# Moving the first weighted sum of a batch from behind the second round of scores to ahead of it

## The chip, the core and the metric

The kernel runs on one core of a Trainium2 chip. The metric is the device time of one execution in microseconds (us). The engines of the core are TensorE (PE in the profile; PEld is its loading of weights), VectorE (DVE), ScalarE (ACT), GpSimd (POOL) and SyncE (SP, which here only issues transfers). Each works through its own list of instructions in order, and they wait for each other by semaphores.

## What is computed

A block of a transformer on `x` of 32 batches with 128 rows of 512 numbers: grouped-query attention (32 query heads of 16 numbers, 8 key and value heads) over a context of 128 rows, then a layer of 8 experts of which each row takes its best two. Both results are added to `x` with a gate. Cut to what matters:

```python
def attention(q, k, v):                      # q: 32 x 128 x 512; k = v: 32 x 128 x 128
    scores = einsum('bkgsd,bktd->bkgst', qh, kh) / 4
    weights = softmax(scores, axis=-1)
    return einsum('bkgst,bktd->bkgsd', weights, vh)

def experts(x):
    logits = tanh(xt @ Wg1.T) @ Wg2.T
    top_idx = top_k(logits, 2);  scores = softmax(top_logits), zero elsewhere
    h = silu(einsum('td,ehd->teh', xt, Wup) + bup)
    return einsum('te,teo->to', scores, einsum('teh,eoh->teo', h, Wdown) + bdown)

x = x + tanh(g_xattn) * attention(layernorm(x), ctx, ctx)
x = x + tanh(g_ffn) * experts(layernorm(x))
```

## The kernel before

The kernel has two phases. The first takes the 32 batches through attention, the second normalisation and the choice of experts. The second multiplies tiles of 128 rows by the weights of their expert and mixes the results. The change is in the first.

The first phase is a software pipeline that is written out by hand. Every engine has a function `step(s, u)`. In step `s` it works on up to eight batches at once, each at another stage: batch `b0 = s` is loaded, `b1 = s - 1` is normalised and transposed, `b2 = s - 2` has its scores computed for the maxima, `b3 = s - 3` and `b4 = s - 4` have their scores computed again, transposed, and exponentiated, `b4` gets its weighted sum of values, `b5 = s - 5` is normalised for the experts, `b6 = s - 6` goes through the gating, and `b7 = s - 7` gets its slots. There are 39 steps; steps 12 to 27 run in a loop of four steps a turn, the others are written out. A part of a step runs only if its batch exists (`valid`). Within a step the order on each engine is the order of the code.

On TensorE a step has four rounds, `scores(0)` to `scores(3)`. A round computes a quarter of the scores of `b2` into `s_ps` (L985), from which VectorE takes the maxima (`maxima`, L770, tile `nmax`). It also computes transposed scores into `st_ps` (L1008 and, for the subtraction of the maximum, L1016), from which ScalarE makes the exponentials (`exps`, L545, tile `probs`). In rounds 0 and 1 these are of `b4` (the second half of its heads), in rounds 2 and 3 of `b3` (the first half of its heads). There is one `s_ps` and one `st_ps`: round `j` must wait until the maximum of round `j - 1` was taken (`max_done`), and its L1008 until the exponential of the round before is done (`exp_done`).

Between the rounds lies the other work of TensorE:

- between rounds 0 and 1: the first gating product of `b6` (L1025) and the transposes of the maxima of `b3` (L1032), which wait for VectorE's `nm_parts` (L778, L780);
- between rounds 1 and 2: two products for the slots of `b7` (L1039, L1040), the second gating product of `b6` (L1044), and the weighted sum of the first half of the heads of `b4`;
- between rounds 2 and 3: the transposes of that sum (`rows_back`, L973), which wait for VectorE's `run` update (L808), the weighted sum of the second half, and the transposes of context and queries of `b1` (L1061, L1068);
- after round 3: transposes of `b5` (L1078) and `rows_back` of the second half.

A weighted sum (`weighted_sum`, L957 to L967) is four matmuls into the four quarters of `bank_a`; in the trace they are eight records of L964. It waits for both exponentials of its half of the heads, for the values, and for the copy of the sum before it out of `bank_a` (ScalarE, `o_out`, L552). For the first half of `b4` the exponentials were made in the step before, when that batch was `b3`.

ScalarE's order in a step: exponential of round 0, copy of the transposed maxima (L559), tanh of the gating (L563), exponential of round 1, copy of the first weighted sum, copy of the values, exponential of round 2, copies of keys and queries, copy of the second weighted sum, exponential of round 3, two more copies. VectorE's order has the four maxima with small routing and normalisation work between them; in steps 30 to 34 it also builds tables for the second phase after the last maximum.

Of the kernel before, what the change touches and what calls it, by code (L numbers as in the profile page):

```python
# [54 lines left out]
def valid(b, n=B):  # L55

    return not isinstance(b, int) or 0 <= b < n


def wait(eng, sem, value):  # L60

    if not isinstance(value, int) or value > 0:
        eng.wait_ge(sem, value)
# [34 lines left out]
def block_kernel(nc, x_d, ctx_d, gx_d, gf_d, wg1_d, wg2_d, w_d, bup_d, bdn_d, out_d):  # L98
# [5 lines left out]
    with top:  # L104
# [836 lines left out]
        def _(pe):  # L941
# [5 lines left out]
            def step(s, u):  # L947
# [3 lines left out]
                b4, p4_, r4 = s - O_OUT, (u - O_OUT) % 2, (u - O_OUT) % RING  # L951
# [5 lines left out]
                def weighted_sum(b, r, grp):  # L957

                    pe.wait_ge(exp_done[grp], 2 * b + 2)
                    pe.wait_ge(v_done, b + 1)  # L960
                    wait(pe, o_copied, 2 * b + grp)
                    for j in range(4):
                        k = 4 * grp + j
                        last = t_.matmul(bank_a[32 * j:32 * j + 32, :], v_aug[r][:, 32 * k:32 * k + 32],  # L964
                                         probs[:, k * G * S:(k + 1) * G * S], start=True, stop=True,
                                         tile_position=(0, 32 * j))
                    last.then_inc(pv_done, 1)  # L967
# [8 lines left out]
                def scores(j):  # L976

                    half, i = j // 2, j % 2
                    b, r, p = (b4, r4, p4_) if half == 0 else (b3, r3, p3_)
                    over = 1 - half  # L980

                    def part(gg):
                        for rr in range(2):
                            row, g_ = ROWS32 * (2 * half + rr), 2 * i + gg
                            last = t_.matmul(s_ps[:, HALF * rr + 2 * P * gg:HALF * rr + 2 * P * (gg + 1)],  # L985
                                             q_t[r2][row:row + ROWS32, P * g_:P * (g_ + 1)],
                                             k_t[r2][row:row + ROWS32, :], start=True, stop=True,
                                             tile_position=(row, 0))
                        return last

                    if valid(b2):
                        if j == 0:
                            pe.wait_ge(qt_copied, b2 + 1)
                            pe.wait_ge(kt_copied, 2 * b2 + 2)
                        wait(pe, max_done, 4 * b2 + j)
                        part(0)
                    if valid(b):
                        if i == 1:
                            pe.wait_ge(exp_done[over], 2 * b + 1)
                        elif over == 1:  # L1000
                            pe.wait_ge(exp_done[0], 2 * b + 2)
                        elif valid(b - 1):
                            pe.wait_ge(exp_done[1], 2 * b)
                        if over == 0 and i == 0:
                            pe.wait_ge(nmt_copied, b + 1)
                        for rr in range(2):
                            row = ROWS32 * (2 * over + rr)
                            t_.matmul(st_ps[:, HALF * rr:HALF * (rr + 1)],  # L1008
                                      k_t[r][row:row + ROWS32, P * i:P * (i + 1)],
                                      q_t[r][row:row + ROWS32, :], start=True, stop=False, tile_position=(row, 0))  # L1010
                    if valid(b2):
                        part(1).then_inc(s_done, 1)
                    if valid(b):
                        for rr in range(2):
                            row = ROWS32 * (2 * over + rr)
                            last = t_.matmul(st_ps[:, HALF * rr:HALF * (rr + 1)], pick[i][row:row + ROWS32, :],  # L1016
                                             nm_t[p][row:row + ROWS32, :], start=False, stop=True,
                                             tile_position=(row, 0))
                        last.then_inc(st_done[over], 1)
# [8 lines left out]
                if valid(b3):  # L1028
                    pe.wait_ge(nm_lo, b3 + 1)
                    pe.wait_ge(qt_copied, b2 + 1 if valid(b2) else B)  # L1030
                    for g_ in range(G):
                        last = t_.transpose(bank_q[:, :].bitcast(BF16)[:, P * g_:P * g_ + P],  # L1032
                                            nm_parts[:, P * g_:P * g_ + P], ident_b[:, :])
                    last.then_inc(nmt_done, 1)
                scores(1)
                if valid(b7):
                    pe.wait_ge(m12_done, b7 + 1)
# [4 lines left out]
                if valid(b6):  # L1042
                    pe.wait_ge(th_done, b6 + 1)
                    t_.matmul(bank_c[:, 0:E], th_sb[:, :], wg2[:, :], start=True, stop=True).then_inc(lg2_done, 1)  # L1044
                if valid(b4):
                    weighted_sum(b4, r4, 0)
                scores(2)
                if valid(b4):
                    if valid(b7):
# [30 lines left out]
                if valid(b4):  # L1080
                    pe.wait_ge(att_done, 2 * b4 + 1)
                    rows_back(b4, 1)

            pipeline(pe, step, STEPS, LOOP0, NA + O_SLOT, RING)
            pe.drain().then_inc(phase1_over, 1)
            pe.wait_ge(phase1_over, 4)
# [83 lines left out]
```

## Time and profile before

| | before |
|---|---|
| median of 3 runs | 760.75 us |
| lowest and highest | 758.91 and 760.9 us |
| the profiled execution, by the clock of the runs | 760.9 us |
| its span from first to last instruction | 759.1 us |
| busy: TensorE, its weight loads | 662.6 us (87%), 456.0 us (60%) |
| busy: VectorE, ScalarE, GpSimd | 555.8 (73%), 383.8 (51%), 295.9 us (39%) |
| granted clock of TensorE, mean | 0.96 |
| chain that ended last, by engine | TensorE 69%, VectorE 13%, transfers 7% |
| moved by DMA | 135.15 MB, 178 GB/s |

The shares are over the whole span, and the two phases differ, so they should be read only as a first hint. The stages must be read apart: the view of windows gives busy times for a stretch, the timeline gives single instructions in order of time. A row of the timeline has the start in us, the duration in us, the engine, the line and operation, the tiles, the count of merged instructions, and in brackets the idle time before it with what ended it. Durations of neighbouring matmuls overlap, as they are pipelined, so what a group of matmuls costs is the distance from its start to the start of what follows.

### The profile page before, as it was taken

To read this page: it belongs to the slowest core of one execution; us is meant where nothing else is said; L and a number is where in the kernel's file an instruction comes from. 1 tells how busy PE (TensorE), PEld (TensorE's weight loads), DVE (VectorE), ACT (ScalarE), POOL (GpSimd) and SP (SyncE) were. 2 spreads that over 40 slices of the span, in tenths; PEclk is the share of its full clock that TensorE was granted. 3 is DMA by queue.
4 is the path that set the end of the run, shared out by engine and by line. 5 is a ranking of instruction groups with operands and counts; after the bars stand their busy time and mean duration, and the time that the engine had idled before them with its cause. 6 is when DMAs were issued, how large, how long until landed. Compare 5 with 4: busy or idle time off the path is not lost.

```text
span 759.1 us, 17887 instructions
## 1 busy us (share of the span) xinstructions
PE 662.6 (87%) x5232; PEld 456.0 (60%) x5232; DVE 555.8 (73%) x1541; ACT 383.8 (51%) x706; POOL 295.9 (39%) x406
## 2 busy tenths in 40 slices
PE   3789999999999999998897799999999999798500
PEld 1445555555555555554543698889998998686400
DVE  3478888888888888888874467767666678687534
ACT  2267777777677777776653233333333334444300
POOL 4133555555564555554435200000000036677574
PEclk9999999999999999999998699999999999999955
DMA  4622444444344443443223844444455477999897
GB/s 148 229 79 87 138 152 146 132 151 149 133 141 137 149 136 132 154 147 115 98 85 131 305 159 142 152 149 146 156 178 182 154 236 238 356 355 341 283 375 244
DMA packets 67847, 135.15 MB, mean 178 GB/s; under 512 B 8640, under 2 KB 12736, under 8 KB 67520
## 3 DMA queue, kind: packets, MB, share of 16 engines
q1 hardware_dynamic: 46432, 81.28, 32.0%
q0 software_dynamic: 10240, 33.56, 12.6%
q10 hardware_dynamic: 11104, 19.42, 8.3%
q8 instruction: 37, 0.61, 0.3%
q14 instruction: 34, 0.28, 0.1%
HBM read 76.04 MB, written 58.20 MB: 177 GB/s over the span
## 4 chain that ended last, share of the span: by engine, by line
PE 69%; DVE 13%; DMA 7%; issue 5%; POOL 4%; ACT 1%; DVEq 0%; POOLq 0%; SPq 0%; ACTq 0%
PE s_ps L985 12%; PE bank_a L964 8%; DVE nmax L770 7%; PE st_ps L1008 7%; PE st_ps L1118 4%; PE st_ps L1119 4%; PE st_ps L1120 4%; PE s_ps L1102 4%; POOL y_late L514 3%; PE bank_b L973 3%; PE st_ps L1016 3%; DMA out<-r_in 2%; PE bank_c L1025 2%; PE bank_b L1131 2%; PE bank_q L1068 2%
## 5 line engine op out<-in xcount | busy, mean ns | idle before, releaser
L770 DVE TENSOR_REDUCE nmax<-s_ps 128x8 f32<-128x1024 f32 x128 | 156.5, 1222 | 62.6 <-PE s_ps L985 61.3
L985 PE MATMUL s_ps<-k_t,q_t 32*128 32x256 f32 x1024 | 151.8, 415 | 18.8 <-DVE nmax L770 15.1
L545 ACT ACTIVATE probs<-st_ps 128x1024 f32<-128x1024 f32 x128 | 131.1, 1024 | 69.2 <-PE st_ps L1016 65.7
L1008 PE MATMUL st_ps<-q_t,k_t 32*128 32x512 f32 x512 | 145.5, 644 | 0.3
L985 PEld LDWEIGHTS s_ps<-k_t,q_t 32*128 32x128 f32 x1024 | 92.2, 192 | 71.0 <-DVE nmax L770 49.5
L493 POOL DMA_INDIRECT y<-expert_out,rows_all x42 | 42.2, 1005 | 193.1 <-DMA expert_out<-y_sb 183.3
L1118 PE MATMUL st_ps<-w_hi,zh 128*128 x312 | 95.2, 305 | 0.7 <-DVE zl L891 0.7
L1119 PE MATMUL st_ps<-w_lo,zh 128*128 x312 | 88.3, 283 | 0.0
L1120 PE MATMUL st_ps<-w_hi,zl 128*128 x312 | 88.1, 283 | 0.0
L629 ACT ACTIVATE t_sb<-u_sb 128x256 f32<-128x256 f32 x78 | 32.6, 418 | 90.4 <-DVE u_sb L899 90.4
L470 POOL DMA_INDIRECT slots<-z,slot_i x64 | 64.3, 1005 | 16.4 <-issue 16.0
L964 PE MATMUL bank_a<-probs,v_aug 128*32 128x512 f32 x512 | 68.2, 605 | 0.0
L1118 PEld LDWEIGHTS st_ps<-w_hi,zh 128*128 128x128 f32 x312 | 59.9, 192 | 1.1 <-issue 1.1
L1119 PEld LDWEIGHTS st_ps<-w_lo,zh 128*128 128x128 f32 x312 | 60.1, 193 | 0.0
L1120 PEld LDWEIGHTS st_ps<-w_hi,zl 128*128 128x128 f32 x312 | 59.7, 191 | 0.0
L891 DVE TENSOR_TENSOR zl<-s_ps,zh 128x512 fp32r<-128x512 f32 x78 | 53.9, 691 | 7.0 <-ACT zh L616 2.6
L461 POOL TENSOR_TENSOR x_res<-x_res,z 128x512 f32<-128x512 f32 x32 | 40.5, 1266 | 25.0 <-DVE z L663 25.0
L1016 PE MATMUL st_ps<-nm_t,pick 32*128 32x512 bf16 x256 | 49.1, 376 | 0.0
L1102 PE MATMUL s_ps<-ident_f,z_s 128*128 128x128 f32 x312 | 48.1, 279 | 1.0 <-DVEq L870 0.9
L616 ACT ACTIVATE zh<-s_ps 128x512 fp32r<-128x512 f32 x78 | 46.3, 593 | 1.7 <-PE s_ps L1102 1.7
L552 ACT ACTIVATE o_sb<-bank_a 128x512 f32<-128x512 f32 x64 | 38.6, 602 | 16.1 <-PE bank_a L964 16.1
L1102 PEld LDWEIGHTS s_ps<-ident_f,z_s 128*128 128x128 f32 x312 | 39.3, 144 | 12.1 <-issue 1.3
(149 smaller groups left out, 1407.1 us busy)
## 6 DMA issues: line engine op xcount, KB each, us to landing
expert_out<-y_sb SPq DMA_DIRECT2D x78, 256.0 KB, 2.7
z_s<-slots ACTq DMA_DIRECT2D x74, 256.0 KB, 2.7
x_in<-in_x SPq DMA_DIRECT2D x32, 256.0 KB, 2.7
wst<-in_w SPq DMA_DIRECT2D x32, 256.0 KB, 2.6
x_res<-in_x SPq DMA_DIRECT2D x32, 256.0 KB, 2.8
x_scratch<-x_res SPq DMA_DIRECT2D x32, 256.0 KB, 2.0
r_in<-x_scratch SPq DMA_DIRECT2D x21, 256.0 KB, 5.7
out<-r_in SPq DMA_DIRECT2D x21, 256.0 KB, 5.4
```

The costliest lines, as they stand in the source:

```text
L470: g.indirect_dma_start(out=slots_d[int(split_at(b7))], out_offset=bass.IndirectOffsetOnAxis(ap=slot_i[q7][:, j:j + 1], axis=0), in_=z[q7][ ...
L545: a.activation(out, st_ps[:, :].rearrange("t (k n) -> t k n", k=2), ACT.Exp, scale=HD ** -0.5).then_inc(exp_done[half], 1)
L770: v.tensor_reduce(out, s_ps[:, :].rearrange("s (r g c t) -> s r g c t", r=2, g=2, c=2), X_AXIS, ALU.max, negate=True).then_inc(max_done, 1)
L891: v.tensor_tensor(zl[p][:, :], bank[p][:, :], zh[p][:, :].bitcast(F32), ALU.subtract).then_inc(zl_done, 1)
L964: last = t_.matmul(bank_a[32 * j:32 * j + 32, :], v_aug[r][:, 32 * k:32 * k + 32], probs[:, k * G * S:(k + 1) * G * S], start=True, stop=True,
L985: last = t_.matmul(s_ps[:, HALF * rr + 2 * P * gg:HALF * rr + 2 * P * (gg + 1)], q_t[r2][row:row + ROWS32, P * g_:P * (g_ + 1)], k_t[r2][r ...
L1008: t_.matmul(st_ps[:, HALF * rr:HALF * (rr + 1)], k_t[r][row:row + ROWS32, P * i:P * (i + 1)], q_t[r][row:row + ROWS32, :], start=True, sto ...
L1016: last = t_.matmul(st_ps[:, HALF * rr:HALF * (rr + 1)], pick[i][row:row + ROWS32, :], nm_t[p][row:row + ROWS32, :], start=False, stop=True ...
L1102: last = t_.transpose(bank[p][:, P * c:P * c + P], z_s[r][:, P * c:P * c + P], ident_f[:, :])
L1118: t_.matmul(o, zh[p][:, P * c:P * c + P], w_hi[:, cols], start=(c == 0), stop=False)
L1119: t_.matmul(o, zh[p][:, P * c:P * c + P], w_lo[:, cols], start=False, stop=False)
L1120: last = t_.matmul(o, zl[p][:, P * c:P * c + P], w_hi[:, cols], start=False, stop=(c == DC - 1))
```

## The change

In TensorE's `step`, the weighted sum of the first half of the heads of `b4` is issued ahead of `scores(1)` instead of ahead of `scores(2)`.

```diff
                     last.then_inc(nmt_done, 1)
+                if valid(b4):
+                    weighted_sum(b4, r4, 0)
                 scores(1)
                 if valid(b7):
...
                 if valid(b6):
                     pe.wait_ge(th_done, b6 + 1)
                     t_.matmul(bank_c[:, 0:E], th_sb[:, :], wg2[:, :], start=True, stop=True).then_inc(lg2_done, 1)
-                if valid(b4):
-                    weighted_sum(b4, r4, 0)
                 scores(2)
```

The lists of VectorE, ScalarE, GpSimd and SyncE are the same before and after. On TensorE, in one of the steps that are in steady state, this is the piece that differs (x3 means three more of the same; in brackets stand the semaphores on which the instruction waits):

```order
 L1032 MATMUL bank_q<-ident_b,nm_parts 128x128 x3
+L964 MATMUL bank_a<-probs,v_aug 32x512 [waits o_copied,v_done,exp_done0]
+L964 MATMUL bank_a<-probs,v_aug 32x512 x3
...
 L1016 MATMUL st_ps<-nm_t,pick 128x512 x2
-L1039 MATMUL bank_b<-m_0,before 128x8 [waits att_done,m12_done]
-L1040 MATMUL bank_b<-m_0,ones_b 128x8
-L1044 MATMUL bank_c<-wg,th_sb 128x8 [waits th_done]
-L964 MATMUL bank_a<-probs,v_aug 32x512 [waits o_copied,v_done,exp_done0]
-L964 MATMUL bank_a<-probs,v_aug 32x512 x3
+L1041 MATMUL bank_b<-m_0,before 128x8 [waits att_done,m12_done]
+L1042 MATMUL bank_b<-m_0,ones_b 128x8
+L1046 MATMUL bank_c<-wg,th_sb 128x8 [waits th_done]
```

The four matmuls of L964 moved over the round of scores that starts with a wait for `max_done`. The three small products kept their place and got new line numbers.

In step 34, where no scores for maxima are left, the rows on TensorE around the second round are these before:

```order
L1032 MATMUL bank_q<-ident_b,nm_parts 128x128 x3
L1008 MATMUL st_ps<-q_t,k_t 128x512 [waits exp_done1]
L1008 MATMUL st_ps<-q_t,k_t 128x512
L1016 MATMUL st_ps<-nm_t,pick 128x512 x2
L1039 MATMUL bank_b<-m_1,before 128x8 [waits att_done,m12_done]
L1040 MATMUL bank_b<-m_1,ones_b 128x8
L1044 MATMUL bank_c<-wg,th_sb 128x8 [waits th_done]
L964 MATMUL bank_a<-probs,v_aug 32x512 [waits o_copied,v_done,exp_done0]
L964 MATMUL bank_a<-probs,v_aug 32x512 x3
L1008 MATMUL st_ps<-q_t,k_t 128x512 [waits nmt_copied,exp_done1]
```

There, too, L964 goes behind the transposes of L1032, and the last row, which waits for the exponential of the round before (`exp_done1`), then follows the three small products.

## Rows read from the trace of the kernel before

**Rows 1.** Windows: start:end, length, then busy us of PE, PEld, DVE, ACT, POOL, granted clock.

```profile
84.15:350.61 266.46, 261.50 (x2416) 142.50 (x2416) 229.41 (x760) 191.77 (x323) 142.74 (x208) 1.00 0.44 144
40.00:50.00 10.00, 8.45 (x77) 4.03 (x76) 6.05 (x8) 7.22 (x12) 1.57 (x2) 1.00 0.30 85
```

**Rows 2.** Timeline of TensorE, the steady step 28.

```profile
316.03 0.48 PE L985 MATMUL s_ps<-k_t,q_t 32*128 32x256 f32 x2 [0.21 <-DVE nmax L770]
...
317.32 1.04 PE L1025 MATMUL bank_c<-z_t,wg 128*8 128x128 f32 x8
318.29 0.40 PE L1032 MATMUL bank_q<-ident_b,nm_parts 128*128 128x128 bf16 x4
318.66 0.48 PE L985 MATMUL s_ps<-k_t,q_t 32*128 32x256 f32 x2
...
320.40 1.06 PE L964 MATMUL bank_a<-probs,v_aug 128*32 128x512 f32 x8
321.40 0.48 PE L985 MATMUL s_ps<-k_t,q_t 32*128 32x256 f32 x2
...
324.96 0.48 PE L985 MATMUL s_ps<-k_t,q_t 32*128 32x256 f32 x2
...
327.56 0.48 PE L985 MATMUL s_ps<-k_t,q_t 32*128 32x256 f32 x2 [0.21 <-DVE nmax L770]
```

**Rows 3.** Timeline of VectorE, step 28.

```profile
317.39 1.22 DVE L770 TENSOR_REDUCE nmax<-s_ps 128x8 f32<-128x1024 f32 x1
...
319.89 1.22 DVE L770 TENSOR_REDUCE nmax<-s_ps 128x8 f32<-128x1024 f32 x1 [0.60 <-PE s_ps L985]
...
322.28 0.15 DVE L808 TENSOR_TENSOR run<-run,bank_b 128x8 f32<-128x8 f32 x1
```

**Rows 4.** Timeline of TensorE, steps 4 and 6, to the start of step 7.

```profile
38.77 0.48 PE L985 MATMUL s_ps<-k_t,q_t 32*128 32x256 f32 x2 [1.24 <-DVE nmax L770]
...
41.27 0.48 PE L985 MATMUL s_ps<-k_t,q_t 32*128 32x256 f32 x2 [0.81 <-DVE nmax L770]
...
61.28 0.48 PE L985 MATMUL s_ps<-k_t,q_t 32*128 32x256 f32 x2 [0.21 <-DVE nmax L770]
...
63.54 0.40 PE L1032 MATMUL bank_q<-ident_b,nm_parts 128*128 128x128 bf16 x4
63.87 0.48 PE L985 MATMUL s_ps<-k_t,q_t 32*128 32x256 f32 x2
...
66.37 0.48 PE L985 MATMUL s_ps<-k_t,q_t 32*128 32x256 f32 x2
66.48 0.70 PE L1008 MATMUL st_ps<-q_t,k_t 32*128 32x512 f32 x2
...
70.03 0.48 PE L985 MATMUL s_ps<-k_t,q_t 32*128 32x256 f32 x2
...
72.62 0.48 PE L985 MATMUL s_ps<-k_t,q_t 32*128 32x256 f32 x2 [0.21 <-DVE nmax L770]
```

**Rows 5.** Timeline of ScalarE, the exponential of round one in steps 28 and 34.

```profile
320.06 1.03 ACT L545 ACTIVATE probs<-st_ps 128x1024 f32<-128x1024 f32 x1 [0.59 <-PE st_ps L1016]
...
393.17 1.03 ACT L545 ACTIVATE probs<-st_ps 128x1024 f32<-128x1024 f32 x1 [0.53 <-PE st_ps L1016]
```

**Rows 6.** Timeline of TensorE, steps 31 and 34.

```profile
350.61 0.48 PE L985 MATMUL s_ps<-k_t,q_t 32*128 32x256 f32 x2 [0.21 <-DVE nmax L770]
...
353.98 0.40 PE L1032 MATMUL bank_q<-ident_b,nm_parts 128*128 128x128 bf16 x4 [1.05 <-DVE nm_parts L780]
355.04 0.48 PE L985 MATMUL s_ps<-k_t,q_t 32*128 32x256 f32 x2 [0.66 <-DVE nmax L770]
...
394.51 1.13 PE L1008 MATMUL st_ps<-q_t,k_t 32*128 32x512 f32 x4
```

**Rows 7.** Timeline of VectorE where the loop turns, ahead of step 16's first maximum.

```profile
177.78 0.23 DVE L778 CAST nm_parts<-nmax 128x32 bf16<-128x32 f32 x1 [0.29 <-issue]
```

## The prediction, made before the changed kernel ran

> **What bounds the kernel now.** The span has two phases: attention and routing up to about 410 us, expert tiles after it. Only the first contains the moved matmuls, so I first asked which engine sets its pace. The view of windows [rows 1] gives, from the start of pipeline step 8 to that of step 31, 261.5 us of TensorE work in 266.5 us, at a granted clock of 1.00 (the 2.4 GHz level); VectorE has 229.4, ScalarE 191.8. So TensorE is nearly full, and a change of its order can gain at most the 5 us that it idles there, and can lose whatever idle time it opens.
>
> Then the timeline of one steady step (step 28) on TensorE [rows 2]. The step has four rounds of scores, and each must wait until VectorE has reduced the one before, because all write the same tile s_ps. Call the starts of the first score matmul of the rounds s0 to s3. They are 316.03, 318.66, 321.40, 324.96, and the next s0 is 327.56. The gaps are 2.63, 2.74, 3.56 and 2.60, together 11.53 us a step. What lies in the gaps besides the 1.29 us of a round (316.03 to 317.32): gating and the transpose of the maxima between s0 and s1, the small routing matmuls and the first weighted sum between s1 and s2, everything else after s2.
>
> The reader should now ask how short a gap can be when TensorE has nothing to fill it with. The early steps answer [rows 4]. In step 4 there is no gating matmul yet: TensorE sat idle 0.81 us before s1 (at 41.27), and the gap was 2.50 us. In step 6 (the gap 63.87 to 66.37) it was 2.50 again. I take **2.50 us as the shortest round trip** score, maximum, score. It is made of 1.23 us until the reduction starts, 1.22 us of reduction, and about 0.06 us back to TensorE (318.66, 319.89, its 1.22 us) [rows 2, 3].
>
> **The change: what moves.** One group of four matmuls (eight records, L964) goes from the gap s1 to s2 into the gap s0 to s1. It costs 1.00 us of TensorE (320.40 to 321.40) [rows 2]. No other engine's order changes, no DMA moves, and no wait is added that is not long satisfied: its probabilities are from the step before, and so is the copy that frees bank_a.
>
> **Gap s0 to s1 grows.** TensorE's own work there is 1.29 of scores, 0.97 of gating (317.32 to 318.29) and 0.33 of transposes. The 0.33 is read in step 6 (63.54 to 63.87) [rows 4], where s1 came 0.14 us after the end of the maximum; in the steady step it is 0.37 [rows 2]. That is 2.59 us, and with the moved group 3.59. Before, the gap was 2.63, since VectorE had a backlog: it started the maximum at 317.39 and TensorE's s1 came 0.05 us after that ended. So only about 0.04 us of the moved 1.00 falls into an existing wait: +0.96 us.
>
> **Gap s1 to s2 shrinks, but only to the round trip.** Without the group TensorE has 1.74 us of work there (2.74 less 1.00), which is less than 2.50. So the gap becomes 2.50 and TensorE idles 0.76 us: -0.24 us. Next to the maximum another wait ends there: the transposed scores of round two need the exponential of round one. That starts 1.40 us after s1 and takes 1.03 [rows 2, 5], so it ends 2.43 after s1. In step 6 the matmul that waits for it started at 66.48, 0.11 after s2 at 66.37 [rows 4], where it otherwise follows after 0.01. So round two takes 0.10 longer, and s2 to s3 is 3.66 us (66.37 to 70.03) instead of 3.56: +0.10. Together s1 to s3 goes from 6.30 to 6.16 us: -0.14 us.
>
> **Gap s3 to s0.** It was 2.60 and stays at 2.59 (70.03 to 72.62) [rows 4]. It could be 2.50 if the 0.09 us of extra latency after an idle TensorE does not occur; I keep 2.59 because that is what the undisturbed steps show.
>
> **The new step** is 3.59 + 6.16 + 2.59 = **12.34 us**. What becomes late next: VectorE's whole order shifts with s1. It starts the maximum of round two at most 2.73 us after that of round one (319.89 to about 322.62), that is 3.96 after s1, and s3 needs it only at 6.16. Its `run` update ended 322.43, 3.77 after s1 [rows 3]; the transposes of the attention output wait for it and would now run at 2.50 + 1.38 = 3.88 after s1. That is covered by 0.11 us, against a handover of 0.05 to 0.15, so it may cost up to 0.04 us a step; I take 0 and keep 0.04 for the range.
>
> **The sum over the steps.**
> - Steps 7 to 30 are 24 steps. They took 72.62 to 350.61 [rows 4, 6], 278.0 us. The mean of 11.58 is above 11.53 because at the loop's turn VectorE loses some time (0.29 us in one of these) [rows 7]; in the new order that hides behind the moved group, since VectorE is no longer last before s1. New: 24 x 12.34 = 296.2 us. **+18.2 us**.
> - Step 6: it already has the 6.16 us and no small wait to fill. **+1.0 us**.
> - Steps 4 and 5: the idle 0.81 before s1 takes up most. TensorE would be ready 1.29 + 0.33 + 1.00 = 2.62 us after s0, and the gap was 2.50. **+0.2 us** for both.
> - Steps 31 to 33: VectorE builds routing tables, so TensorE waited 1.05 us for the maxima's parts and 0.66 us before s1 (355.04) [rows 6]. Transposes from 353.98, 0.33 and 1.00 more give 355.31: +0.27, less 0.14, three times. **+0.4 us**.
> - Step 34 has no score rounds but the same order. The exponential that ran from 393.17 for 1.03 us comes 1.00 later, ends 395.20, and the matmuls that stood at 394.51 wait for it until about 395.29 [rows 5, 6]. **+0.8 us**. Step 35 is of the same kind with fewer matmuls; no row shows it, between 0 and 1.0 us, I take **0.4**.
>
> Sum: 18.2 + 1.0 + 0.2 + 0.4 + 0.8 + 0.4 = 21.0 us. The profiled execution took 760.9 us by the clock of the runs (span 759.1, 1.8 around it), 0.15 above the median of 760.75. Forecast **781.9 us**. The second phase is only shifted.
>
> **Rivals.**
>
> *The group hides (the other side: faster).* TensorE's records may cover waits, as matmul ends are modelled. In the steady step s1 comes 0.05 us after the end of a maximum, which is what a waiting engine looks like. If the whole 1.00 us fell into such a hidden wait, s0 to s1 would stay and only the -0.14 would remain: 27 steps (7 to 33) x 0.14 = 3.8 us, 757.1 us. It decides from the point at which more than 0.86 us of hidden wait exists per step. Against it: step 4 shows the true wait, 0.81 us, without gating; step 6 has the 0.97 us of gating in the same place and its gap is 2.59, so the gating used the wait up and 0.09 more [rows 4]. Room in steady steps is then a few hundredths. 3%.
> The Trainium skill (Perfetto Trace Analysis, Identifying the Most-Contended Engine) warns that the busy share of matmuls does not tell how near TensorE is to its limit, and names the share of weight loads instead. Weight loads are 142.5 of 266.5 us here, 53% [rows 1]; read as free room, they would speak for this rival and its 757.1 us, and the steps 4 and 6 speak against reading them so.
>
> *No change.* If the round trip were shorter than 1.74 us, TensorE's work alone would set s1 to s2, and the 1.00 us would only change places: 761 us. Against it, no gap before a waiting s1 or s2 is under 2.50 [rows 4]. That the change doesn't do what it says (the order on TensorE is otherwise) I can exclude by the order of instructions. 4%.
>
> *More is lost.* (a) The exponential or the `run` update comes later than by the handovers that I used, and each of the 24 steps loses another 0.3 us: 789 us, 6%. (b) TensorE idles more and its granted clock falls. From 40 to 50 us it worked 8.45 of 10 us and kept 1.00 [rows 1]; the new step would have about 11.3 of 12.34 us, more than that. At 0.9 of the clock, 11.3 us of work would take 1.25 us more a step, 30 us, 812 us. 3%.
>
> **How the numbers follow.** The forecast has 84%. Low end: s3 to s0 at 2.50 (24 x 0.09 = 2.2) and no late exponential (24 x 0.10 = 2.4) give 777.3, and the runs of before lay up to 2.0 under the profiled one: 775.3. High end: s1 to s3 stays at 6.30 (27 x 0.14 = 3.8) and the `run` update costs 0.04 (1.0): 786.7. The range 775.3 to 787.0 leaves out the rivals, 16%. Slower by over 0.3% (2.3 us, about what a measurement of this kernel can tell from no change): forecast and *more is lost*, 93%. Same 4%, faster 3%.
>
> **What the profile of the changed kernel would show.** Right: s0 to s1 about 3.59, s1 to s2 2.50 with an idle TensorE of some 0.76 us before s2, released by the maximum; s2 to s3 3.66; a step of 12.3; VectorE's idle before the maximum of round one up from 0.60 to about 1.5 us; the granted clock at 1.00 until 400 us; the second phase of equal length. Wrong: s0 to s1 under 3.4 (a hidden wait), or s1 to s2 under 2.4 (a shorter round trip), or a wait before the matmuls at L973.

## The result, and the profile after

| | before | after |
|---|---|---|
| median (lowest to highest) | 760.83 us (758.91 to 762.45, 4 runs) | 781.51 us (778.14 to 788.87, 4 runs) |
| the profiled execution, its span | 760.9, 759.1 us | 787.2, 785.5 us |
| ratio of after to before, 95% interval | | 1.029 [1.021, 1.037] |

The change made the kernel slower by 2.9%. The forecast was 781.9 us, the range 775.3 to 787.0. The traced execution of after took 787.2 us, 5.7 over the median; where those microseconds lie is told below. Medians are over all executions; ratios leave out those that took over 1.5% longer than the fastest of the same kernel.

The page of the kernel after: its engines' busy times, and from the costliest groups VectorE's maxima and TensorE's scores, with the idle time before them and what ended it.

```profile
PE 669.8 (85%) x5232; PEld 457.4 (58%) x5232; DVE 553.6 (70%) x1541; ACT 379.9 (48%) x706; POOL 294.7 (38%) x406
...
L770 DVE TENSOR_REDUCE nmax<-s_ps 128x8 f32<-128x1024 f32 x128 | 156.3, 1221 | 90.6 <-PE s_ps L985 87.1
L985 PE MATMUL s_ps<-k_t,q_t 32*128 32x256 f32 x1024 | 152.9, 416 | 38.3 <-DVE nmax L770 33.6
```

The counts of instructions are the same and so is the work. TensorE's recorded busy time grew by 7.2 us (from 662.6, with ends of matmuls that are modelled), its idle time by 19.2 (from 96.5 to 115.7): what grew is mainly waiting. On the page of before, TensorE was idle 18.8 us ahead of its scores (15.1 of them ended by a maximum), and VectorE 62.6 us ahead of its maxima. Now it is 38.3 (33.6) and 90.6 us. Each engine waits more for the other, which is the picture of a chain that has lost its filling, not of an engine with more to do.

The timeline of TensorE, step 28 of the kernel after (the step of [rows 2]):

```profile
339.71 0.49 PE L985 MATMUL s_ps<-k_t,q_t 32*128 32x256 f32 x2 [0.21 <-issue]
...
341.04 1.04 PE L1025 MATMUL bank_c<-z_t,wg 128*8 128x128 f32 x8
342.01 0.40 PE L1032 MATMUL bank_q<-ident_b,nm_parts 128*128 128x128 bf16 x4
342.34 1.07 PE L964 MATMUL bank_a<-probs,v_aug 128*32 128x512 f32 x8
343.34 0.48 PE L985 MATMUL s_ps<-k_t,q_t 32*128 32x256 f32 x2
...
345.84 0.48 PE L985 MATMUL s_ps<-k_t,q_t 32*128 32x256 f32 x2 [0.69 <-DVE nmax L770]
345.95 0.70 PE L1008 MATMUL st_ps<-q_t,k_t 32*128 32x512 f32 x2
...
349.50 0.49 PE L985 MATMUL s_ps<-k_t,q_t 32*128 32x256 f32 x2
...
352.09 0.48 PE L985 MATMUL s_ps<-k_t,q_t 32*128 32x256 f32 x2 [0.21 <-DVE nmax L770]
```

The reader should take the differences of the starts of L985. The gaps s0 to s1, s1 to s2, s2 to s3 and s3 to s0 are 3.63, 2.50, 3.66 and 2.59 us, 12.38 together; in step 30 and in steps 6 and 7 the first is 3.58 and the step 12.34. Forecast were 3.59, 2.50, 3.66, 2.59 and 12.34. Ahead of s2 stands the new wait, 0.69 us, ended by the maximum, and L1008 follows s2 by 0.11 us, as in step 6 of before [rows 4], since it waits for the exponential.

VectorE in the same step (timeline of the kernel after, to be held against [rows 3]):

```profile
344.56 1.22 DVE L770 TENSOR_REDUCE nmax<-s_ps 128x8 f32<-128x1024 f32 x1 [1.59 <-PE s_ps L985]
...
346.96 0.15 DVE L808 TENSOR_TENSOR run<-run,bank_b 128x8 f32<-128x8 f32 x1
```

Its idle time before this maximum was 0.60 us and is 1.59. The `run` update ends 3.77 us after s1 (347.11 less 343.34), and the transposes at L973 that wait for it began at 347.22: covered, as the forecast took it, with nothing added.

Step 31, where VectorE's tables set the pace (timeline of TensorE of the kernel after, against [rows 6]):

```profile
376.78 0.48 PE L985 MATMUL s_ps<-k_t,q_t 32*128 32x256 f32 x2 [0.21 <-DVE nmax L770]
...
380.16 0.40 PE L1032 MATMUL bank_q<-ident_b,nm_parts 128*128 128x128 bf16 x4 [1.05 <-DVE nm_parts L780]
380.49 1.07 PE L964 MATMUL bank_a<-probs,v_aug 128*32 128x512 f32 x8
381.48 0.49 PE L985 MATMUL s_ps<-k_t,q_t 32*128 32x256 f32 x2
```

The wait of 1.05 us for the maxima's parts is unchanged, and the moved group now fills the 0.66 us that TensorE waited before s1. The gap is 4.70 instead of 4.43: +0.27, the forecast number.

What does not fit is in the loop. Timelines of the kernel after, the turn from step 13 to 14: first ScalarE's exponential of round three, then TensorE.

```profile
160.42 1.02 ACT L545 ACTIVATE probs<-st_ps 128x1024 f32<-128x1024 f32 x1 [0.99 <-PE st_ps L1016]
```

```profile
159.14 0.38 PE L1016 MATMUL st_ps<-nm_t,pick 32*128 32x512 bf16 x2
...
160.66 0.70 PE L985 MATMUL s_ps<-k_t,q_t 32*128 32x256 f32 x4
161.50 0.70 PE L1008 MATMUL st_ps<-q_t,k_t 32*128 32x512 f32 x2
```

The scores on which this exponential waits ended at 159.52 (159.14 and its 0.38), but it started at 160.42, 0.9 us late. L1008 of the next round needs it and stands 0.84 us behind its s0, and the gap s0 to s1 becomes 4.41 us. Eight exponentials of steps 11 to 26, all of round three, started 0.89 to 0.94 us after the end of their last scores.

VectorE was late, too. Its maximum of round three in step 14 (timelines of VectorE, then TensorE, of the kernel after):

```profile
172.78 1.23 DVE L770 TENSOR_REDUCE nmax<-s_ps 128x8 f32<-128x1024 f32 x1 [1.13 <-PE s_ps L985]
```

```profile
171.98 0.38 PE L985 MATMUL s_ps<-k_t,q_t 32*128 32x256 f32 x2
```

Its scores ended at 172.36 (171.98 and 0.38), and it started 0.42 us later; in the other steps this maximum starts 0.09 us behind them. Ten maxima of round three in steps 11 to 26 started 0.34 to 0.42 us behind their scores, six of them in steps in which the exponential was late as well. The 16 steps that begin with step 11 took 204.5 us instead of 16 x 12.34 = 197.4: an excess of 7.0 us that the sum of the forecast does not have. Against the third trace of the same kernel, below, where these steps took 197.1, about 4.4 us more lie in the gaps s0 to s1 (the exponentials) and 2.9 in the gaps s3 to s0 (the maxima).

### The profile page after: what moved, and what is told of

Read it like the earlier page. It is cut to its first block, busy times and chain, and to the rows that moved or that the text cites. A ratio compares the mean times of both kernels' runs of the same rounds, so it can differ in the third digit from the quotient of the medians.

```text
span 785.5 us, 17887 instructions
## 1 busy us (share of the span) xinstructions
PE 669.8 (85%) x5232; PEld 457.4 (58%) x5232; DVE 553.6 (70%) x1541; ACT 379.9 (48%) x706; POOL 294.7 (38%) x406
## 4 chain that ended last, share of the span: by engine, by line
PE 71%; DVE 12%; POOL 5%; issue 5%; DMA 4%; ACT 1%; another core or an unknown queue 0%; ACTq 0%; DVEq 0%; POOLq 0%; SPq 0%
PE s_ps L985 12%; DVE nmax L770 8%; PE bank_a L964 8%; PE st_ps L1008 7%; PE st_ps L1118 4%; PE st_ps L1120 4%; PE st_ps L1119 4%; PE s_ps L1102 4%; PE bank_c L1025 3%; PE bank_b L973 3%; PE st_ps L1016 3%; POOL y_late L514 2%; PE bank_c L1131 2%; PE bank_b L1131 2%; PE bank_b L1132 2%
## 5 line engine op out<-in xcount | busy, mean ns | idle before, releaser
L770 DVE TENSOR_REDUCE nmax<-s_ps 128x8 f32<-128x1024 f32 x128 | 156.3, 1221 | 90.6 <-PE s_ps L985 87.1
L985 PE MATMUL s_ps<-k_t,q_t 32*128 32x256 f32 x1024 | 152.9, 416 | 38.3 <-DVE nmax L770 33.6
L1008 PE MATMUL st_ps<-q_t,k_t 32*128 32x512 f32 x512 | 145.3, 642 | 1.1 <-ACT probs L545 0.7
L985 PEld LDWEIGHTS s_ps<-k_t,q_t 32*128 32x128 f32 x1024 | 91.5, 192 | 88.6 <-DVE nmax L770 44.1
L964 PE MATMUL bank_a<-probs,v_aug 128*32 128x512 f32 x512 | 68.4, 605 | 0.0
L885 DVE TENSOR_TENSOR hl<-bank_q,hh 128x256 fp32r<-128x256 f32 x39 | 16.6, 424 | 38.7 <-ACT hh L611 35.3
```

The lines of the kernel that those rows point to most:

```text
L770: v.tensor_reduce(out, s_ps[:, :].rearrange("s (r g c t) -> s r g c t", r=2, g=2, c=2), X_AXIS, ALU.max, negate=True).then_inc(max_done, 1)
L1008: t_.matmul(st_ps[:, HALF * rr:HALF * (rr + 1)], k_t[r][row:row + ROWS32, P * i:P * (i + 1)], q_t[r][row:row + ROWS32, :], start=True, sto ...
```

## The experiments

Theory: between two rounds lies at least the round trip of 2.50 us. TensorE's work in a gap costs nothing up to that and all of its time above it. The sum was moved into a gap that was full and out of one that it had filled above the round trip. Rivals: the cost is the move itself (place or waits), TensorE's work alone sets the pace, or the loop makes the cost.

**Without the loop.** In both kernels the 39 steps of the first phase were written out:

```diff
-    with eng.Fori(0, (last - first) // unroll) as i:
-        for u in range(unroll):
-            step(i * unroll + (first + u), (first + u) % unroll)
-    for s in range(last, steps):
+    for s in range(first, steps):
         step(s, s % unroll)
```

Expected of the kernel before in this form:

> The kernel before with all 39 steps of the first phase written out, no loop. Open question: in the trace of the changed kernel, the steps in the loop (12 to 27) took 12.3 to 13.4 us instead of the 12.34 of the written-out ones, 7 us in all. Theory A (the loop itself makes engines wake late, and the old order hides most of it): here only the 0.39 us at three turns and 0.1 more at four go away, about 1.5 us, so 759.4 us. Theory B (the late wake-ups have nothing to do with the loop): 760.8, no change.

Measured: 762.52 us, ratio to before 1.0037 [1.0002, 1.0072]. In its trace every step from 7 to 30 takes 11.52 us, and the stretch from step 7 to step 31 took 276.5 us (72.25 to 348.78) instead of 278.0, the 1.5 us of theory A. The median did not follow. The traced execution, with 757.47 us the fastest of its ten, did: it was 3.4 us under the traced one of before, though TensorE's granted clock between 350 and 400 us was 0.93 in this trace and 1.00 in that of before. Over its executions the mean clock lay between 0.944 and 0.962 (median 0.955), in the 19 of before beside them between 0.952 and 0.966 (median 0.960).

Expected of the changed kernel in this form:

> The changed kernel without the loop. Theory A: every step from 6 to 30 takes 12.34 us, the 7 us go away: 787.2 (profiled run) less 7.0 = 780.2 us, and the spread between executions shrinks from some 10 us to 2. Ratio to the kernel before about 1.026. Theory B: steps between 12.3 and 13.4 us remain, 781 to 787 us, with the same spread.

Measured: 786.69 us (782.9 to 790.06), ratio 1.033 [1.026, 1.040]. The steps are as theory A says: 25 from 6 to 30, all of 12.33 to 12.35 us, no late exponential and no late maximum. Both kernels without the loop so give the cost of the change by itself: 12.34 us a step against 11.52, +0.82, or 296.1 against 276.5 us from step 7 to step 31. The loop is not what costs. The total misses the 780.2 us of theory A, and the spread between executions did not shrink to 2 us but was 7. The windows show where the time went. They give the length, the busy us of TensorE, its weight loads, VectorE, ScalarE and GpSimd, then the granted clock.

```profile
400.00:410.00 10.00, 9.21 (x82) 4.58 (x82) 8.52 (x30) 5.39 (x8) 4.21 (x6) 1.00 0.22 81
410.00:420.00 10.00, 9.34 (x52) 3.19 (x48) 5.22 (x31) 4.31 (x6) 3.20 (x5) 0.78 0.21 79
420.00:430.00 10.00, 10.00 (x42) 4.39 (x40) 2.66 (x8) 3.51 (x5) 2.58 (x3) 0.54 0.22 80
```

Between 410 and 420 us, after the last scores (407.4) and with the rest of step 34 and step 35 still to do, the granted clock falls from its upper level (2.4 GHz) nearly to the lower one (0.50, 1.2 GHz). From the last score to the last weighted sum it took 26.5 us; in the first trace of the changed kernel, where the clock stayed at 1.00 there, 19.8. That is 6.7 us, as much as the loop's late starts had cost. So there are two disturbances, and neither is the gap. The trace of before has a fall of the clock as well (0.60 in its window from 410 to 420 us, 0.50 from 420 to 430), but there the last weighted sum had begun at 406.4: it falls on the change to the second phase.

**A second and a third trace of the changed kernel,** to see whether the late exponentials recur.

> The changed kernel once more, unchanged, for a second trace. In the first trace the exponential of round three started 0.9 us late in 8 of the steps 11 to 26, and the loop's steps took 7.0 us more than 12.34 each. Theory A (the loop makes ScalarE wake late after a long wait, by chance): again some late ones of about 0.9 us, in other steps, and 2 to 9 us of excess; written-out steps at 12.34. Theory B (it was a single disturbance): no late one, the loop's steps at 12.34 +- 0.1.

> The changed kernel unchanged, for a third trace. The first trace had 8 exponentials that started 0.9 us late in the loop and 7.0 us of excess there, the second none. Either it recurs (chance of the execution) or the first trace was the only one of its kind; in both cases the steps outside of the loop take 12.34 us.

Measured: 781.04 us (776.98 to 789.22, 4 executions, the traced one 789.22), ratio 1.024 [1.017, 1.032], and 778.29 us in the single run. In neither trace is an exponential or a maximum of round three late; the steps in the loop take 12.25 to 12.45 us, those outside of it 12.34. The timeline of TensorE of the third trace, starts of steps 7 and 31:

```profile
73.95 0.48 PE L985 MATMUL s_ps<-k_t,q_t 32*128 32x256 f32 x2 [0.21 <-DVE nmax L770]
...
369.78 0.48 PE L985 MATMUL s_ps<-k_t,q_t 32*128 32x256 f32 x2 [0.21 <-DVE nmax L770]
```

24 steps in 295.8 us, where 296.2 were forecast and before had 278.0; the second trace has 295.8 as well. This is the clean measure of the change in this stretch: +17.8 us. The two executions differ by 10.9 us all the same, and all but 0.7 of that lies behind the start of step 31: the second trace has a granted clock of 0.50 from 420 to 430 us and 0.61 from 430 to 440, the third 1.00 and 0.80.

**ScalarE's list alone without the loop,** to find where a late start comes from.

```diff
-            pipeline(act, step, STEPS, LOOP0, NA + O_SLOT, RING)
+            for s in range(STEPS):
+                step(s, s % RING)
```

> The changed kernel, where ScalarE's list alone is written out without the loop; the other engines keep it. If the late exponential comes from ScalarE's own loop (its registers, its branch), none is late here and the loop's steps take 12.34 to 12.44 us: some 5 to 7 us less than the first trace of the changed kernel in the first phase. If it comes from a late signal of TensorE's loop, 0.9 us remain in about every second step.

Measured: 782.15 us, ratio 1.030 [1.023, 1.038]; 24 steps in 295.8 us, no late start. But the changed kernel with the loop on ScalarE had none either in two of three traces, so this does not tell the two sources apart. That VectorE's maxima were late in the first trace, too, speaks against a source in ScalarE's list alone. It stays open.

**A narrow sum in its old place** (*thin_before*). The columns 64 to 511 of the first weighted sum are left out from batch 1 on:

```diff
-                        last = t_.matmul(bank_a[32 * j:32 * j + 32, :], v_aug[r][:, 32 * k:32 * k + 32],
-                                         probs[:, k * G * S:(k + 1) * G * S], start=True, stop=True,
+                        last = t_.matmul(bank_a[32 * j:32 * j + 32, lo:hi], v_aug[r][:, 32 * k:32 * k + 32],
+                                         probs[:, k * G * S + lo:k * G * S + hi], start=True, stop=True,
...
-                    weighted_sum(b4, r4, 0)
+                    weighted_sum(b4, r4, 0, 0, 512 if isinstance(b4, int) and b4 == 0 else 64)
```

> The kernel before, where the first weighted sum of a batch, in its old place, computes 64 of its 512 columns (from batch 1 on), so some 0.8 us of TensorE work per step are left out. Theory of the round trip: the gap s1 to s2 falls from 2.74 only to 2.50 us, and the late exponential gives 0.10 back: 27 steps x 0.14 = 3.8 us, 757.0 us. Rival (TensorE's work sets the pace in every gap): 0.8 x 30 = 24 us, 737 us.

Its timeline of TensorE in step 30, from s1 on:

```profile
346.34 0.48 PE L986 MATMUL s_ps<-k_t,q_t 32*128 32x256 f32 x2
...
348.08 0.32 PE L964 MATMUL bank_a<-probs,v_aug 128*32 128x64 f32 x8
348.84 0.48 PE L986 MATMUL s_ps<-k_t,q_t 32*128 32x256 f32 x2 [0.45 <-DVE nmax L770]
```

The gap is 2.50 us, with a wait of 0.45. The undisturbed steps take 11.39 us instead of 11.52: of some 0.75 us of work that was taken out, 0.13 came back. That is the round trip's number, and it excludes that TensorE's work alone sets the pace, since that rival wanted 0.8 a step. From step 7 to step 31 it took 275.1 us against 278.0. The total was 762.87 us, ratio 1.000 [0.996, 1.004], not 757.0. Here too the granted clock fell, and earlier than in before, which had 1.00 from 60 to 80 us and 0.80 from 400 to 420:

```profile
60.00:80.00 20.00, 18.68 (x158) 10.19 (x150) 13.39 (x29) 12.19 (x22) 4.80 (x8) 0.85 0.31 95
...
400.00:420.00 20.00, 19.58 (x89) 8.05 (x90) 7.46 (x37) 8.22 (x12) 5.81 (x8) 0.60 0.21 73
```

This is the slowest of its eleven executions (776.92 us), and its step 4 took 14.9 us against 11.3 in before, though columns are left out only from step 5 on. So the undisturbed steps can be compared, but the windows do not show that the edit lowered the clock. Over all eleven the mean clock was 0.937 to 0.960 (median 0.951), against a median of 0.960 in before.

**The narrow sum in the new place** (*thin_after*). The same columns left out of the changed kernel.

> The changed kernel, where the moved sum computes 64 of its 512 columns from batch 1 on (the other columns are left out). Theory of the round trip: s0 to s1 is 2.59 plus what 64 columns take, 0.1 to 0.3 us, and s1 to s3 stays 6.16: 11.4 to 11.6 us a step, 757 to 762 us. Rival (the move costs by its place or its waits): 12.3 us a step, 780 us.

Its timeline of TensorE in step 30:

```profile
340.29 0.48 PE L986 MATMUL s_ps<-k_t,q_t 32*128 32x256 f32 x2 [0.21 <-DVE nmax L770]
...
342.88 0.32 PE L964 MATMUL bank_a<-probs,v_aug 128*32 128x64 f32 x8
343.12 0.48 PE L986 MATMUL s_ps<-k_t,q_t 32*128 32x256 f32 x2
...
345.63 0.48 PE L986 MATMUL s_ps<-k_t,q_t 32*128 32x256 f32 x2 [0.69 <-DVE nmax L770]
```

Measured: steps of 11.59 us outside the loop, with s0 to s1 of 2.83 to 2.84 (the 64 columns take 0.25), s1 to s2 of 2.50, s2 to s3 of 3.66. The same narrow sum in its old place gave 11.39, so moving it cost 0.20 us a step, about its 0.25 less the 0.04 that was free in s0 to s1; moving the whole sum cost 0.82. So the place and the waits of the move cost nothing that shows; the columns that are moved do. From step 7 to step 31 it took 278.6 us (275.1 in the old place). The total, of two executions only, was 768.99 us, ratio 1.010 [1.002, 1.019], above the 757 to 762 that were expected, again with a fallen clock (0.54 in its window from 400 to 410 us).

**Half of the columns moved** (*half*). Columns 0 to 255 ahead of round one, 256 to 511 ahead of round two:

```diff
                 if valid(b4):
-                    weighted_sum(b4, r4, 0)
+                    weighted_sum(b4, r4, 0, 0, 256, False)
                 scores(1)
...
+                if valid(b4):
+                    weighted_sum(b4, r4, 0, 256, 512)
                 scores(2)
```

> The changed kernel, but only the first 256 columns of the moved weighted sum are computed ahead of round one, the other 256 stay ahead of round two. Theory of the round trip: s0 to s1 is 1.29 + 0.97 + 0.33 + 0.50 = 3.09, s1 to s2 stays at the round trip of 2.50 (its work is 1.74 + 0.50 = 2.24), s2 to s3 3.66, s3 to s0 2.59: 11.84 us a step, which is +6.2 us over steps 7 to 30, +0.5 for step 6, -0.4 for steps 31 to 33, +0.4 at the end: 767.5 us, and up to 5 more from late wake-ups in the loop. Rival (the cost is the move as such, or each group costs a fixed time whatever its columns): 781 us or more.

The timeline of TensorE of this kernel in step 28:

```profile
323.23 0.48 PE L986 MATMUL s_ps<-k_t,q_t 32*128 32x256 f32 x2 [0.21 <-DVE nmax L770]
...
325.81 0.64 PE L964 MATMUL bank_a<-probs,v_aug 128*32 128x256 f32 x8
326.38 0.48 PE L986 MATMUL s_ps<-k_t,q_t 32*128 32x256 f32 x2
...
328.12 0.64 PE L964 MATMUL bank_a<-probs,v_aug 128*32 128x256 f32 x8
328.88 0.48 PE L986 MATMUL s_ps<-k_t,q_t 32*128 32x256 f32 x2
```

Measured: 768.16 us, ratio 1.011 [1.004, 1.017]. Half of the columns takes 0.57 us (325.81 to 326.38), not 0.50, so s0 to s1 is 3.15 and the step 11.91 instead of 11.84. The second half sits in the gap s1 to s2 free of cost: that gap is 2.50 with it, as without it in the changed kernel.

**The gating in place of the sum** (*swap*). The first gating product (0.97 us) goes where the moved sum had been, behind round one. Of the edit, TensorE's part is shown; ScalarE's tanh moved behind its first copy of a sum.

```diff
                 scores(0)
-                if valid(b6):
-                    pe.wait_ge(zt_copied, b6 + 1)
...
                 scores(1)
+                if valid(b6):
+                    pe.wait_ge(zt_copied, b6 + 1)
...
+                scores(2)
                 if valid(b6):
                     pe.wait_ge(th_done, b6 + 1)
...
-                scores(2)
```

> The changed kernel, with the first gating product (L1025, 0.97 us) taken out of the gap s0 to s1 and put behind round one, where the moved sum was; the second gating product goes behind round two, and ScalarE's tanh behind its first copy of a sum. Theory of the round trip: s0 to s1 is back at VectorE's 2.63; s1 to s2 has 1.29 + 0.97 + 0.12 = 2.38 us of work and stays at 2.50; s2 to s3 is 3.66 + 0.31 = 3.97; s3 to s0 2.59: 11.69 us a step, 767 us in all. Rival (the sum ahead of round one is what costs, by its place): 781 us as in the changed kernel.

Its timeline of TensorE in step 29:

```profile
333.64 0.48 PE L985 MATMUL s_ps<-k_t,q_t 32*128 32x256 f32 x2 [0.21 <-DVE nmax L770]
...
335.22 0.40 PE L1026 MATMUL bank_q<-ident_b,nm_parts 128*128 128x128 bf16 x4 [0.22 <-DVE nm_parts L780]
335.55 1.07 PE L964 MATMUL bank_a<-probs,v_aug 128*32 128x512 f32 x8
336.54 0.48 PE L985 MATMUL s_ps<-k_t,q_t 32*128 32x256 f32 x2
...
339.04 0.48 PE L985 MATMUL s_ps<-k_t,q_t 32*128 32x256 f32 x2
...
342.79 0.48 PE L985 MATMUL s_ps<-k_t,q_t 32*128 32x256 f32 x2
```

Measured: 770.94 us, ratio 1.012 [1.006, 1.019]. The gaps are 2.90, 2.50, 3.75 and 2.59, 11.74 us. The sum stands at its new place and the kernel has most of its time back: 0.97 us of other work left the gap, and the step lost 0.60 against the changed kernel (11.74 instead of 12.34). Two terms of mine were off and nearly cancel. The transposes of L1032 (L1026 here) had been covered by the gating product; without it they wait for VectorE's `nm_parts`, and s0 to s1 is 2.90 instead of 2.63. And the second gating product costs 0.09 us behind round two, not 0.31. The total is 4 us over the expected 767: in its trace the three turns of the loop cost 0.4 to 0.5 us each, and steps 31 and 32, with the granted clock at 0.93 from 350 to 400 us, took 15.0 and 15.3 us against 13.5 and 13.7 in the changed kernel.

**A version that is faster than both.** If s3 to s1 is set by VectorE's backlog (5.22 us) and VectorE idles 0.81 us ahead of the last maximum, some backlog can go there. TensorE's order is that of before.

```diff
+                if valid(b0):
+                    dve.wait_ge(x_loaded[p0_], ring2(b0, p0_))
+                    v.bn_stats(st_n[:, :], x_in[p0_][:, :]).then_inc(n_stats, 1)
                 if valid(b2):
                     maxima(3)
-                if valid(b0):
-                    dve.wait_ge(x_loaded[p0_], ring2(b0, p0_))
-                    v.bn_stats(st_n[:, :], x_in[p0_][:, :]).then_inc(n_stats, 1)
```

> The kernel before (TensorE's order untouched); on VectorE the statistics of the next batch (L849, 0.68 us) go ahead of the last maximum, where it idles 0.81 us, instead of behind it, where they are part of the backlog of 2.73 us that sets s3 to s1 (5.22 us). Theory of the gaps: s0 to s1 falls from 2.63 to TensorE's own 2.59 (24 x 0.04 = 1.0 us), the 0.39 us at three turns of the loop go (1.2), and in steps 31 to 33, where VectorE's tables set the gap, 0.68 each (2.0): 4.2 us, 756.7 us. Rival (VectorE's backlog hides behind TensorE's work anyway, or the statistics now delay the last maximum): 760.8 us or more.

Measured: **755.15 us** (12 runs), ratio 0.993 [0.990, 0.995]: a gain of 0.7%, small but clear of the noise. Its timelines, VectorE in step 29, then TensorE in steps 30 and 31:

```profile
333.84 0.68 DVE L847 BATCH_NORM_STATS2 st_n<-x_in 128x6 f32<-128x512 f32 x1
334.73 1.22 DVE L770 TENSOR_REDUCE nmax<-s_ps 128x8 f32<-128x1024 f32 x1 [0.21 <-PE s_ps L985]
```

```profile
336.10 0.48 PE L985 MATMUL s_ps<-k_t,q_t 32*128 32x256 f32 x2 [0.21 <-DVE nmax L770]
...
338.69 0.48 PE L985 MATMUL s_ps<-k_t,q_t 32*128 32x256 f32 x2
...
350.24 0.40 PE L1032 MATMUL bank_q<-ident_b,nm_parts 128*128 128x128 bf16 x4 [0.33 <-DVE nm_parts L780]
```

The statistics fit into the idle time with 0.21 us to spare, the maximum is not later, s0 to s1 is 2.59 outside the loop (2.58 to 2.69 in it), the turns of the loop cost nothing visible (no step from 7 to 30 over 11.49), and the wait for the tables in step 31 fell from 1.05 to 0.33 us. Steps 31 and 32 gained 0.7 us each as expected, step 33 nothing (9.3 us in both). From step 7 to step 31 it took 274.8 us (72.81 to 347.58), 3.2 less than before.

## Why the prediction was right

**Gap s0 to s1** (forecast 3.59): 3.58 to 3.63 outside the loop, in the loop 3.58 to 3.68 where nothing was late (up to 4.41 in the first trace). TensorE's own work had been read from a step in which the maximum came early, and the moved 1.00 us was charged whole but for 0.04. *thin_after* and *half* show that the charge goes by the columns.

**Gap s1 to s2** (2.50): 2.50 in every step from 7 to 30 of the changed kernel, of *half* and of *swap*, all with less than 2.50 us of work there. In *thin_before* and *thin_after* it was 2.50, too, but for the steps at the turns of the loop (2.58). The early steps of before had held the answer. The late exponential and its 0.10 us came out too: 3.66 for s2 to s3.

**The rivals.** The hidden wait is excluded: s0 to s1 grew by 0.95 us in the written-out kernels (2.63 to 3.58). The round trip below 1.74 us is excluded by the 2.50. Of the warnings under *more is lost*, the `run` update cost nothing, and the granted clock stayed at 1.00 through the steps that were to wait more.

**The sum.** The stretch from step 7 to step 31 came to +17.8 us in the undisturbed traces, against 18.2; the 0.4 is that the steps in the loop have a gap s3 to s0 of 2.50, not 2.59, while s0 to s1 is up to 0.10 longer in half of them and s2 to s3 0.10 longer in four. That the time lost at the loop's turns would hide behind the moved group came out but for such tenths: the first step of a turn takes 12.45 us, where before it took up to 12.00 against 11.52. Steps 4 to 6: +1.2, as forecast (35.08 us in the third trace against 33.85). Steps 31 to 35, to the last weighted sum: 57.06 against 55.83 us, +1.2 in the first trace, against 1.6. The term that was too large there is step 35, for which I took 0.4 us; it cost 0.1, since TensorE had waited in that step already (0.81 us ahead of L973, now 1.24).

**The missing parts.** The forecast had the second phase only shifted and the clock at 1.00 until 400 us. The clock did hold until 400 us in all three traces, but in two of the three it fell between 410 and 420 us, still in the first phase. From the last weighted sum to the end the three took 351.6, 352.8 and 348.1 us, before 352.7, so the second phase was of equal length to about 1%. And the late starts in the loop, 7.0 us in the first trace, were in no term; the rival (a) had the mechanism, a later exponential, at 7 us and 6%, but as a steady cost and not as one that comes and goes, and without VectorE's late maxima. That the median lies 0.4 us from the forecast is partly luck: single executions spread over 11 us, and in the three traces these two account for most of it.

**The busy share.** The Trainium skill (Perfetto Trace Analysis, Identifying the Most-Contended Engine) warns against the busy share of matmuls as a measure of how near TensorE is to its limit. This case agrees: TensorE's 261.5 of 266.5 us [rows 1] look like an engine that sets the pace by its work, and it did not do so alone. The share of weight loads (53%), read as free room, would have led to 757.1 us, and that did not come either. *thin_before* shows what the room in before is: with some 0.75 us of TensorE work less per step, the step fell by 0.13.

## What to carry to other kernels

Where two engines hand a single buffer to and fro, write down the gaps between the rounds, and for each the round trip (from a step in which nothing fills it) and the work that fills it. To a first approximation the time is the sum of the larger of the two over the gaps, so filling is free only up to the round trip. Here, moving work of 1.00 us from a gap that is 0.24 over it into one that is full but for 0.04 cost 0.82 us a step (0.96 less 0.24, and 0.10 for a later exponential), though the total work and every dependency stayed as they were. Then look at the other side of the handover: here the gain (0.7%) lay in VectorE's idle 0.81 us, not in TensorE's order.

## What the runs showed of the hardware

- A waiting engine may start late for no reason that the trace shows: in one trace of the changed kernel ScalarE eight times, 0.9 us behind the end of its input, and VectorE ten times, 0.34 to 0.42 us instead of 0.09, always at round three and within steps 11 to 26; in none of two other traces. Without the loop there was none, but one trace without it does not prove the loop to be the cause.
- With less work on TensorE the mean clock was not higher but a little lower. With 64 of 512 columns in the old place (*thin_before*, 11 executions) its median was 0.951, in before 0.960 (19 executions), and the gain of the steps, some 3 us, did not reach the median. What lowers it was not tried by itself.
- The end of the first phase is where executions differ. With the granted clock at 0.78 and 0.54 from 410 to 430 us, the way from the last score to the last weighted sum took 26.5 us, with the clock at 1.00 it took 19.8. TensorE was busy by its records for 9.34 and 10.00 of 10 us in those two windows, so a busy TensorE can be one with a lower clock.
